# Expert steps of 256 tokens with the hidden units on the partitions and the first layer's weights streamed

**Trace summary.** How to read it: one execution, slowest core, us unless ns; L and a number is a source line. 1 busy time by engine, 2 the same in 40 slices (tenths; PEclk the granted TensorE clock), 3 DMA queues, 4 the chain that set the end, 5 groups by cost and what they waited for, 6 DMA issues and landing times.

```text
span 1847.3 us, 37820 instructions
## 1 busy us (share of the span) xinstructions
PE 1666.5 (90%) x14536; PEld 1458.9 (79%) x14536; DVE 1204.9 (65%) x2591; ACT 868.7 (47%) x1587; POOL 539.2 (29%) x752
## 2 busy tenths in 40 slices
PE   4999999999944999997799998999989999899995
PEld 3888888888843888886688887887878888788884
DVE  3688888888857666665545556655666646666465
ACT  3555555555524333433355355553555535555353
POOL 0245445454554444444211012111111111111111
PEclk8999999999966999999799999999999999999997
DMA  3121221222213222221100000000000000000000
GB/s 104 31 93 52 66 82 65 72 69 69 71 39 95 70 67 68 70 70 54 36 13 12 12 24 24 13 23 12 23 24 12 24 12 24 12 13 1 12 13 23
DMA packets 56604, 77.02 MB, mean 42 GB/s; under 512 B 6990, under 2 KB 47567, under 8 KB 56304
## 3 DMA queue, kind: packets, MB, share of 16 engines
q1 hardware_dynamic: 46592, 48.13, 8.5%
q0 software_dynamic: 9840, 26.48, 4.1%
HBM read 48.12 MB, written 27.47 MB: 41 GB/s over the span
## 4 chain that ended last, share of the span: by engine, by line
PE 57%; DVE 5%; ACT 5%; issue 1%; DMA 0%; POOL 0%; DVEq 0%; ACTq 0%; POOLq 0%; SPq 0%
PE c_ps_s L89 4%; PE c_ps_t L1863 3%; PE c_ps_s L91 3%; PE c_ps_s L90 3%; PE c_ps_t L1864 3%; PE c_ps_t L1868 3%; PE c_ps_t L1762 3%; ACT c_prob L1678 3%; DVE c_nmax L1922 2%; PE c_ps_o L1775 2%; PE c_ps_o L1780 2%; PE c_ps_o L1776 2%; PE b_ps_y L91 2%; PE b_ps_y L90 2%; PE b_ps_y L89 2%; PE b_ps_h L91 2%
## 5 line engine op out<-in xcount | busy, mean ns | idle before, releaser
L1918 DVE TENSOR_TENSOR c_ptl<-c_ps_t,c_pth 128x512 f16<-128x512 f32 (+3 forms) x160 | 93.4, 605 | 118.2 <-ACT c_pth L1673 117.2
L1673 ACT ACTIVATE c_pth<-c_ps_t 128x512 f16<-128x512 f32 (+3 forms) x160 | 81.0, 534 | 168.7 <-PE c_ps_t L1762 168.7
L2024 DVE TENSOR_TENSOR c_hl<-c_sq,c_hh 128x512 fp32r<-128x512 f32 x128 | 88.5, 691 | 86.8 <-ACT c_hh L1727 85.9
L1621 POOL TENSOR_TENSOR c_ve<-c_mv,g_eps 128x1 f32<-128x1 f32 x64 | 13.5, 211 | 442.2 <-DVE c_mv L1991 442.2
L1775 PE MATMUL c_ps_o<-c_vh,c_pth 128*128 128x256 f16 x544 | 128.6, 275 | 10.4 <-ACT c_pth L1673 9.1
L1678 ACT ACTIVATE c_prob<-c_ps_s,c_nmax 128x128 f32<-128x128 f32 (+7 forms) x64 | 74.6, 1166 | 124.5 <-DVE c_nmax L1922 124.5
L1776 PE MATMUL c_ps_o<-c_vl,c_pth 128*128 128x256 f16 x544 | 127.9, 273 | 0.0
L89 PE MATMUL c_ps_s<-c_xh,c_eh 128*128 128x512 f32 (+3 forms) x320 | 121.6, 380 | 6.5 <-DVE c_el L1939 6.5
L1922 DVE TENSOR_REDUCE c_nmax<-c_ps_s 128x1 f32<-128x128 f32 (+7 forms) x64 | 82.3, 1286 | 63.2 <-PE c_ps_s L1757 63.2
L91 PE MATMUL c_ps_s<-c_xh,c_el 128*128 128x512 f32 (+3 forms) x320 | 117.0, 366 | 0.0
L90 PE MATMUL c_ps_s<-c_xl,c_eh 128*128 128x512 f32 (+3 forms) x320 | 116.7, 365 | 0.0
(11 more groups left out here) (359 smaller groups left out, 6012.7 us busy)
## 6 DMA issues: line engine op xcount, KB each, us to landing
b_xin<-routed SPq DMA_DIRECT2D x72, 129.0 KB, 2.1
a_raw<-in_xT_dram SPq DMA_DIRECT2D x32, 256.0 KB, 3.0
a_rows<-in_x_dram SPq DMA_DIRECT2D x16, 512.0 KB, 4.2
raw_w<-in_mw_dram SPq DMA_DIRECT2D x16, 512.0 KB
c_x<-x SPq DMA_DIRECT2D x16, 512.0 KB, 3.8
out_dram<-c_fin POOLq DMA_DIRECT2D x16, 512.0 KB, 3.4
s_table<-in_table_dram SPq DMA_DIRECT2D x1, 1313.5 KB, 6.0
x<-b_x,b_ids POOLq DMA_INDIRECT x72, 2.6
```

**Old kernel.**

| | us |
|---|---|
| median of 3 runs (lowest, highest) | 1849.91 (1848.73, 1850.69) |
| profiled execution, its own time | 1849.1 |
| its span | 1847.3 |
| TensorE, VectorE, ScalarE, GpSimd busy | 1666.5, 1204.9, 868.7, 539.2 |
| granted TensorE clock, mean over the span | 0.964 of full speed |

**Task.**

```python
def _L0_ffn_ref(x, W1, b1, W2, b2, Wg, bg):
    B, S, D, H, E = (8, 1024, 256, 512, 8)
    logits = jnp.einsum('bsd,de->bse', x, Wg) + bg
    probs = jax.nn.softmax(logits, axis=-1)
    top1 = jnp.argmax(probs, axis=-1)
    out = jnp.zeros_like(x)
    for e in range(E):
        coef = jnp.where(top1 == e, probs[..., e], 0.0)[..., None]
        h = jax.nn.gelu(jnp.einsum('bsd,dh->bsh', x, W1[e]) + b1[e], approximate=False)
        y = jnp.einsum('bsh,hd->bsd', h, W2[e]) + b2[e]
        out = out + coef * y
    return out
...
x = _layernorm(x + _L0_attn_ref(...), axis=-1)
x = _layernorm(x + _L0_ffn_ref(...), axis=-1)
x = _layernorm(x + _L1_attn_ref(x, L1_attn_R), axis=-1)
x = _layernorm(x + _L1_ffn_ref(x, L1_ffn_W_fc, L1_ffn_W_proj), axis=-1)
```

**Change tried.** A step takes 256 tokens (39 steps in place of 72) and runs its two halves through the second layer. The first layer's weights are the stationary operand, so the units lie on the partitions and the hidden tile needs no turning; its bias is an operand of the gelu. W1 with its bias is loaded per step from HBM (514 KB, a ring of three) and split in each step: the high part by ScalarE, the low part half by VectorE, half by GpSimd. In the setup, W1 is no longer split and SP writes the padding by direct DMAs of 256 rows, where GpSimd wrote 128 rows by indirect ones.

```diff
-CAP = T + P
+WIDE = 2 * P
+CAP = T + WIDE
-STEPS = 72
+STEPS = T // WIDE + EXPERTS - 1
...
# layer0_attention: loads of raw weights
-                loads += [(5 * i + 2, weights_load, i) for i in range(2 * EXPERTS)]
+                loads += [(9 * i + 4, weights_load, i) for i in range(EXPERTS)]
...
# setup_experts, sync
+                sp.wait_ge(got, 16)
+                sp.wait_ge(pads, 3)
+                sp.dma_start(dr["routed"][PAD_ROW:PAD_ROW + WIDE, :].rearrange("(j p) d -> p j d", p=P), pad[:, :, :]).then_inc(got, 16)
+                for e in range(EXPERTS):
+                    end = sp.value_load(tail[0:1, e:e + 1], min_val=0, max_val=PAD_ROW)
+                    sp.dma_start(dr["routed"][bass.ds(end, WIDE), :].rearrange("(j p) d -> p j d", p=P), pad[:, :, :]).then_inc(got, 16)
+                sp.wait_ge(got, 16 * (EXPERTS + 2))
...
# setup_experts, gpsimd
-                for e in range(EXPERTS):
-                    pool.indirect_dma_start(out=dr["routed"][:, :],
-                                            out_offset=bass.IndirectOffsetOnAxis(ap=tail[:, e:e + 1], axis=0),
-                                            in_=pad[:, :], in_offset=None).then_inc(padded, 16)
...
# setup_experts, vector
-                for i, (given, w, at) in enumerate(weights[:EXPERTS]):
-                    if i >= AHEAD:
-                        dve.wait_ge(high, i + 3)
-                    dve.tensor_tensor(w[1][:, at], given[:, at], f32(w[0][:, at]), SUB)
...
# experts, tensor
-            def turn_h(it, a):
...
+            def hidden(s):
+                pe.wait_ge(w1h_done, s + 1)
+                pe.wait_ge(w1l_half, s + 1)
+                pe.wait_ge(w1l_rest, s + 1)
+                pe.wait_ge(xl_done, s + 1)
+                if s >= 2:
+                    pe.wait_ge(gelu_done, 2 * (s - 1))
+                for p in range(2):
+                    for i in range(2):
+                        out = ps_h[s % 2][p][:, i, :]
+                        for k in range(KC):
+                            at = slice(k * HID + (2 * p + i) * P, k * HID + (2 * p + i) * P + P)
+                            pe.matmul(out, w1h[s % 2][:, at], xh[s % 2][:, k, :], start=i == 0 and k == 0, stop=False, skip_group_check=True)
+                            pe.matmul(out, w1h[s % 2][:, at], xl[s % 2][:, k, :], start=False, stop=False, skip_group_check=True)
+                            ins = pe.matmul(out, w1l[s % 2][:, at], xh[s % 2][:, k, :], start=False, stop=i == 1 and k == KC - 1,
+                                            skip_group_check=True)
+                    ins.then_inc(h_ready, 1)
+
+            def output(s, e):
+                if s >= 2:
+                    pe.wait_ge(r_done, s - 1)
+                pe.wait_ge(hh_done, 2 * s + 2)
+                outs = [ps_y[s % 2][:, j, :] for j in range(2)]
+                for j in range(2):
+                    pe.matmul(outs[j], m["ones"][:, :], m["b2"][:, bass.ds(e * D, D)], start=j == 0, stop=False, skip_group_check=True)
+                for k in range(HC):
+                    at = bass.ds(e * EXPERT_W + k * D, D)
+                    for j in range(2):
+                        h = hh[s % 2][:, k, j * P:(j + 1) * P]
+                        pe.matmul(outs[j], h, w2[0][:, at], start=False, stop=False, skip_group_check=True)
+                        pe.matmul(outs[j], h, w2[1][:, at], start=False, stop=False, skip_group_check=True)
+                pe.wait_ge(hl_done, 2 * s + 2)
...
+            for s in range(STEPS):
+                if s + 2 < STEPS:
+                    turn_x(s + 2)
+                e = slot(pe, "expert", s)
+                if s + 1 < STEPS:
+                    hidden(s + 1)
+                if s == 0:
+                    pe.wait_ge(w2_low, EXPERTS)
+                output(s, e)
...
# experts, scalar
+            def high_w1(s):
+                act.wait_ge(w1_got[s % W1_RING], 16 * (s // W1_RING + 1))
+                if s >= 2:
+                    act.wait_ge(h_ready, 2 * (s - 1))
+                act.activation(w1h[s % 2][:, :], w1[s % W1_RING][:, 0:EXPERT_W], ACT.Copy).then_inc(w1h_done, 1)
...
+            for s in range(STEPS):
+                if s + 2 < STEPS:
+                    high_x(s + 2)
+                    high_w1(s + 2)
+                if s + 1 < STEPS:
+                    high_h(s + 1)
...
# experts, vector
+            for s in range(STEPS):
+                if s >= 1:
+                    moments(s - 1)
+                if s + 2 < STEPS:
+                    low_x(s + 2)
+                    low_w1(s + 2)
+                if s + 1 < STEPS:
+                    low_h(s + 1, 0)
+                if s >= 1:
+                    norm(s - 1)
+                if s + 1 < STEPS:
+                    low_h(s + 1, 1)
...
# experts, gpsimd
+            for s in range(STEPS):
+                if s + 3 < STEPS:
+                    low_w1(s + 3)
+                pool.wait_ge(mv_done, s + 1)
...
+                send(s)
```

More of the change, by code:

```diff
@@ L1085, with setup_experts @@
 HC = HID // P
-STEPS = 72
-AHEAD = 4
 DVE_SHARE = 5
-TURN_OF = 4
-LATE_AT = 40
-def setup_experts(nc, ctx, dr, c, raw_w, raw_got):
+RING, W1_RING, SENDS = 4, 3, 3
+LATE_AT = 21
+def setup_experts(nc, ctx, dr, c, raw_w2, raw_got):
     def keep(name, shape, dt):
@@ L1098, in setup_experts @@
     m = {}
-    m["w1"], m["w2"] = [[keep(f"w{i + 1}h", [P, EXPERTS * EXPERT_W], F32R), raw_w[i][1]] for i in range(2)]
-    m["b1"] = keep("b1", [P, EXPERTS * HID], F32R)
+    m["w2"] = [keep("w2h", [P, EXPERTS * EXPERT_W], F32R), raw_w2[1]]
     m["b2"] = keep("b2", [P, EXPERTS * D], F32R)
@@ L1105, in setup_experts @@
     m["ident"], m["mhalf"], m["eps"] = c["ident"], c["mhalf"], c["eps"]
-    biases = [(m["b1"], dr["mb1"], EXPERTS * HID), (m["b2"], dr["mb2"], EXPERTS * D)]
-    weights = [(raw_w[i][0], m[f"w{i + 1}"], slice(e * EXPERT_W, (e + 1) * EXPERT_W)) for i in range(2) for e in range(EXPERTS)]
-    m["later"] = weights[EXPERTS:]
+    biases = [(m["b2"], dr["mb2"], EXPERTS * D)]
+    m["later"] = [(raw_w2[0], m["w2"], slice(e * EXPERT_W, (e + 1) * EXPERT_W)) for e in range(EXPERTS)]
     with ExitStack() as tmp:
@@ L1218, in experts @@
     with ctx:
[L1219 to L1233, removed]
@@ L1244, in experts @@
[L1244 to L1247, removed]
+        xin = [sb(f"xin{i}", [P, 2, ROW], F32) for i in range(RING)]
+        w1 = [sb(f"w1{i}", [P, EXPERT_W + HC], F32) for i in range(W1_RING)]
+        w1h = [sb(f"w1h{i}", [P, EXPERT_W], F32R) for i in range(2)]
+        w1l = [sb(f"w1l{i}", [P, EXPERT_W], F32R) for i in range(2)]
+        xh = [sb(f"xh{i}", [P, KC, WIDE], F32R) for i in range(2)]
@@ new lines, in experts @@
+        xl = [sb(f"xl{i}", [P, KC, WIDE], F32R) for i in range(2)]
+        hid = sb("hid", [P, HC, WIDE], F32)
+        hh = [sb(f"hh{i}", [P, HC, WIDE], F32R) for i in range(2)]
+        hl = [sb(f"hl{i}", [P, HC, WIDE], F32R) for i in range(2)]
+        r = [sb(f"r{i}", [P, 2, D], F32) for i in range(2)]
+        stats, ve = sb("stats", [P, 2, 6], F32), sb("ve", [P, 2], F32)
+        mv = [sb(f"mv{i}", [P, 2, 2], F32) for i in range(2)]
+        rstd = [sb(f"rstd{i}", [P, 2], F32) for i in range(2)]
@@ new lines, in experts, with sig @@
+        x2 = [sb(f"x2{i}", [P, 2, D], F32) for i in range(SENDS)]
+        ids = [sb(f"ids{i}", [P, 2], I32) for i in range(SENDS)]
+        ps_x = [ctx.enter_context(nc.psum_tensor(f"b_ps_x{i}", [P, KC, WIDE], F32)) for i in range(2)]
+        ps_h = [[ctx.enter_context(nc.psum_tensor(f"b_ps_h{i}{p}", [P, 2, WIDE], F32)) for p in range(2)] for i in range(2)]
+        ps_y = [ctx.enter_context(nc.psum_tensor(f"b_ps_y{i}", [P, 2, D], F32)) for i in range(2)]
+        def sig(name):
+            return nc.alloc_semaphore("b_" + name)
@@ new lines, in experts @@
+        got, w1_got = [sig(f"got{i}") for i in range(RING)], [sig(f"w1_got{i}") for i in range(W1_RING)]
+        w1h_done, w1l_half, w1l_rest = sig("w1h_done"), sig("w1l_half"), sig("w1l_rest")
+        xt_ready, xh_done, xl_done = sig("xt_ready"), sig("xh_done"), sig("xl_done")
+        h_ready, gelu_done, hh_done, hl_done = sig("h_ready"), sig("gelu_done"), sig("hh_done"), sig("hl_done")
+        y_ready, r_done, st_done, mv_done = sig("y_ready"), sig("r_done"), sig("st_done"), sig("mv_done")
@@ L1249, in low_w2 @@
+        ve_done, rstd_done, x2_done = sig("ve_done"), sig("rstd_done"), sig("x2_done")
+        w2_low = sig("w2_low")
+        sent = [sig(f"sent{i}") for i in range(SENDS)]
         def low_w2(eng, chunks):
@@ L1251, in low_w2, with slot, load @@
                 eng.tensor_tensor(w[1][:, at], given[:, at], f32(w[0][:, at]), SUB).then_inc(w2_low, 1)
-        def slot(eng, name, j):
+        def slot(eng, name, s):
             k = 0 if name == "row" else 1
-            return eng.value_load(m["table"][0:1, k, j:j + 1], min_val=0, max_val=PAD_ROW if k == 0 else EXPERTS - 1)
```

(233 more changed lines are left out.)

119 lines of the change are left out of this document (24 added, 95 removed).

**Outcome.** Run time went down by 0.91%.

The changed kernel takes 1831.7 us (median of 4 runs, 1829.53 to 1835.53) beside 1849.32 us before: 17.6 us less, ratio 0.9909 (95% interval 0.9887 to 0.993). The profiled execution took 1829.53 us, its span 1827.5 us.

What follows compares the result with a forecast made beforehand. TensorE, busy 99.88 of 100 us, was taken to set the pace. Gains of 27 (steps), 6 (setup) and 2 (pipeline ends), less 1 for lengthened steps, made 34 us: 1816 us, between 1800 and 1834.

Steps and rivals of the forecast that it cites:

- TensorE's own work, 6.44 us a wide step: Expert loop: 50 matmuls of 256 columns and four transposes take TensorE 6.44 us; 39 steps cost 251 for 278, gaining 27.
- That TensorE would set the step: Expert loop: VectorE's 5.3 us a step fits under TensorE's 6.44; lengthened steps cost at most 1 us in all.
- That VectorE's and GpSimd's weight subtractions would hold each other up: Expert loop: GpSimd subtracts at the same moment as VectorE, lengthening some steps; at most 1 us charged to TensorE.
- The way to the other side: Expert loop: stretched subtractions and in-order waits make a step 7.5 us, total 1857 us; slower by over 0.2% had chance 0.07.
- The setup, 6 us: Before the expert loop: VectorE's 9.17 us weight subtraction goes, SP's padding takes part of its place; 6 us gained.
- The start and the end of the pipeline, 2 us gained: Both ends of the expert loop's pipeline: one wide step less, credited with 2 us.

**Why the time fell by half of what was summed.**

The time was forecast at 1816 us, 34 us less than before, and came out at 1831.7 us, 17.6 less. Direction and range were right, the latter by 2.3 us; the size was twice what came. The main cause is a closed wait loop between GpSimd and VectorE that set the step at 6.98 us where TensorE's work is 6.39: opened by a change of order alone, the kernel takes 20.9 us less. The test of whether TensorE would set the step had looked at how full each engine is, and not at who waits for whom.

- **TensorE's own work, 6.44 us a wide step: right.** With GpSimd's scatters moved one step later, TensorE is busy 100.00 of 100 us and a step takes 6.39 us.
- **That TensorE would set the step, "I charge none of it to TensorE ... beyond 1 us in all": this step failed.** In the changed kernel a step takes 6.98 us, set by a closed loop through two engines that are each less than full (VectorE 89, GpSimd 71 of 100 us). GpSimd subtracts its half of the weights, computes the rstd, waits for VectorE to normalise with it, scatters, and only then subtracts again. From the first to the last step's second layer, 16.7 us were gained where 29.3 stood in the sum by the same measure (71 x 3.86 - 38 x 6.44): 12.6 us short, of which 1 had been charged. With the scatters one step later, and nothing else changed, the kernel takes 1810.8 us, 20.9 less, and this stretch takes 240.0 us in place of 258.7. So the loop cost 18.7 us there, more than the shortfall. By luck the sum erred the other way as well: it had 244.7 us for the 240.0 and, before the change, 274.1 for 275.4, and these 6 us hid a third of what the loop cost. One more power of two columns in the loop makes the kernel 24.7 us longer. That is the main cause, and it is shown from both sides.
- **That VectorE's and GpSimd's weight subtractions would hold each other up: right in kind, wrongly priced.** I named it, took 5.3 us against 6.44 for VectorE as room enough, and charged nearly nothing. It matters where it falls: 0.46 us of it are in the loop, ahead of GpSimd's addition of the epsilon. (The power, held up by another of VectorE's subtractions, has 0.34 us more in the loop: 1.06 us, and 0.72 where nothing held it.) With VectorE's half cut to 64 of 512 columns (the rest left out) the same loop turns in 6.52 us and the kernel takes 1812.5 us; with the whole low part on VectorE it takes 1809.0. Either part of the loop alone, the order or the holding up, stays nearly hidden behind TensorE; together they cost about 20 us. With both taken away it is 1810.1 us, no better than with one.
- **The way to the other side, a 7.5 us step by subtractions that stretch each other and "the in-order waits between four engines": the right kind of trouble at half its size.** It was two engines, and 6.98 us.
- **The setup, 6 us: right.** The loop's first operation comes 7.9 us earlier, the first second layer 6.7. What ends the setup is now the padding by SP: one issue per 1.04 us (8.35 us for eight), and their landing. That SP writes it is worth much of the gain: with GpSimd writing the same 256 rows per expert by indirect DMAs, the changed kernel takes 1847.2 us, as long as the kernel before (which needed half as many of those DMAs).
- **The start and the end of the pipeline, 2 us gained: not seen.** From the last second layer to the next layer's first load it took 8.0 us before and 15.1 now, 7.1 more. The sum had about 0.6 us more here: the 2 us of credit, less the 2.6 by which one wide step of 6.44 us is longer than one of 3.86. The last step's second layer and everything behind it is for 256 tokens; and GpSimd comes out of the loop behind, so that the last three steps' scatters follow each other 4.9 us apart, as the timeline shows:

```profile
843.23 1.02 POOL L1458 DMA_INDIRECT x<-b_x,b_ids  x1 [1.60 <-DVE b_x L1415]
844.56 0.98 POOL L1458 DMA_INDIRECT x<-b_x,b_ids  x1 [0.30 <-issue]
...
848.17 1.02 POOL L1458 DMA_INDIRECT x<-b_x,b_ids  x1 [1.60 <-DVE b_x L1415]
...
853.11 1.02 POOL L1458 DMA_INDIRECT x<-b_x,b_ids  x1 [1.60 <-DVE b_x L1415]
```

With the scatters one step later this stretch takes 13.6 us (823.2 to 836.8), so only 1.5 of the 7.1 us go with the order of the scatters; that the other 5.6 are the wide step's own was not tried.

**What to carry to other kernels.**

Summing each engine's work per step and comparing it with the bottleneck's is not enough: follow every in-order queue once round and look for a wait on something that the same queue released earlier in the same step. Such a loop costs its whole latency, waits and start-up gaps included, even where its engines are less than full (here 71 and 89 us of 100); put one step between the release and the use, and it opens. Look also at what a rewrite does to the order of the queues: the loop came from scattering each step's rows in the same step, which the kernel before had not done. The tail of a longer step is to be priced as well.

**What the runs showed of the hardware.**

- **VectorE's and GpSimd's subtractions took turns; they did not share.** Beside GpSimd's subtraction of 512 columns (1.31 us), VectorE's took 1.93 us for 512 columns and 1.48 us for 64: it ended 0.1 us after GpSimd's in the second case, so it stood still until GpSimd was through. At the start of the loop VectorE went first: its 512 columns took 0.69 us and GpSimd's 1.77. GpSimd's small operations waited too when a subtraction of VectorE was under way: the addition of two columns took 0.67 us behind one and 0.19 to 0.22 otherwise, the power 1.06 behind one and 0.68 with VectorE waiting. A record's length thus holds the time that the operation was kept waiting. The Trainium skill, "SBUF — State Buffer", section "SBUF: two separate sides", has it that the pair of ports which the two engines share is an exclusive lock, held for the whole instruction, between a VectorE operation with two SBUF inputs and a GpSimd one that reads SBUF. By that rule, the trace agrees in all of these. Which one goes first can't be read from the recorded starts alone: VectorE's record begins 0.07 us ahead of GpSimd's (700.62 and 700.69), but the operation in front of it on VectorE ends only at 700.71.
- **A power that had already begun did not hold VectorE up.** In the first step of the changed kernel's loop GpSimd's power starts 0.14 us ahead of VectorE's subtraction, both read SBUF, and they run side by side in 0.73 and 0.68 us (each takes 0.68 alone). VectorE's record ends 0.09 us behind the power's; had it stood still until then, it would end some 0.6 us behind, an estimate from the 1.93 us case, where it ended 0.55 us behind GpSimd's subtraction. So the turns are not taken for the whole of every GpSimd instruction, and here the measurement differs from the rule just given:

```profile
590.50 0.73 POOL L1475 TENSOR_TENSOR b_rstd<-b_ve,g_mhalf 128x2 f32<-128x2 f32 x1
590.64 0.68 DVE L1385 TENSOR_TENSOR b_w1l<-b_w,b_w1h 128x512 fp32r<-128x512 f32 x1
```

- **An engine with little recorded busy time need not have room.** The Trainium skill, "Perfetto Trace Analysis", section "GPSIMD Engine Instruction", advises to time GpSimd by the spacing of its starts and not by the recorded durations. Here the spacings close the loop to 6.98 us. GpSimd's recorded busy time, 71 us in 100, looks like room; the rest is mostly the 1.61 us a step in which its scatter waits for VectorE.
- **A scatter that had to wait starts 0.83 us after what it waited for** (VectorE's record ends at 704.52, the scatter begins at 705.35). With its data ready, it follows GpSimd's power by 0.20 us. This gap of 0.83 us was part of the loop.
